# Transformer block in split precision: output weight fetches, stack reads and the second norm's variance moved between engines

**Profiler page.** One profiled execution on the slowest core, in us unless ns is written; L12 is line 12 of the kernel. 1 busy time (PEld: TensorE's weight loads), 2 busy tenths in 40 slices (PEclk: granted clock), 3 DMA queues, 4 the chain that ended last, 5 costly groups with the idle time before them and its releaser, 6 DMA issues.

```text
span 363.5 us, 6167 instructions; the slowest of 8 cores (360.8 to 363.5 us)
## 1 busy us (share of the span) xinstructions
PE 332.3 (91%) x2132; PEld 291.2 (80%) x2132; DVE 238.7 (66%) x473; ACT 204.4 (56%) x395; POOL 143.1 (39%) x153
## 2 busy tenths in 40 slices
PE   1789998999999999999969895999999999999990
PEld 1578886888888988898748674899999999999960
DVE  3586156566474757677656557999886776878355
ACT  1532154466554656778868673768675675765310
POOL 0669345936566556787987414100000000000021
PEclk9999999999999999999989999999999999999997
DMA  6993677768476484898787427999999988700003
GB/s 182 318 309 140 140 169 160 170 217 174 107 173 161 103 198 102 217 280 230 221 240 254 103 72 236 316 313 343 328 332 341 358 293 281 244 5 3 0 2 121
DMA packets 27148, 72.31 MB, mean 199 GB/s; under 512 B 5428, under 2 KB 10692, under 8 KB 24420
## 3 DMA queue, kind: packets, MB, share of 16 engines
q1 hardware_dynamic: 27112, 71.86, 68.5%
HBM read 64.51 MB, written 7.42 MB: 198 GB/s over the span
## 4 chain that ended last, share of the span: by engine, by line
PE 76%; DVE 7%; POOL 5%; issue 4%; ACT 4%; DMA 3%; DVEq 0%; ACTq 0%; POOLq 0%
PE bank L605 23%; PE bank L446 16%; PE bank L640 11%; PE bank L422 10%; PE bank L548 5%; PE bank L569 4%; PE bank L540 3%; PE bank L493 3%; POOL wv_lo L1142 2%; DMA w_raw<-in_w_qk 2%; DVE bn L861 2%; DVE probs L973 2%; ACT pt_hi L743 1%; DMA x_in<-in_x 1%; PE bank L455 1%
## 5 line engine op out<-in xcount | busy, mean ns | idle before, releaser
L1117 POOL TENSOR_TENSOR rstd<-var_eps,neg_half 128x1 f32<-128x1 f32 x10 | 5.5, 550 | 146.4 <-DVE var_eps L864 146.4
L735 ACT ACTIVATE probs<-probs,neg_max 128x256 f32<-128x256 f32 x64 | 39.3, 615 | 26.6 <-DVE neg_max L973 26.2
L954 DVE TENSOR_REDUCE w_max<-gu_raw 128x1 f32<-128x1024 int32 (+1 forms) x44 | 52.1, 1187 | 0.0
L1159 POOL TENSOR_SCALAR probs<-probs,p_inv 128x256 f32<-128x256 f32 x64 | 36.7, 586 | 34.8 <-DVE p_inv L994 34.6
L605 PE MATMUL bank<-yt_hi,gu_hi 128*128 128x256 f32 (+1 forms) x352 | 49.1, 283 | 0.7 <-ACT yt_hi L771 0.7
L605 PE MATMUL bank<-yt_lo,gu_hi 128*128 128x256 f32 (+1 forms) x352 | 49.1, 283 | 0.0
L605 PEld LDWEIGHTS bank<-yt_hi,gu_hi 128*128 128x128 f32 (+1 forms) x352 | 46.2, 188 | 2.6 <-ACT yt_hi L771 1.0
L759 ACT ACTIVATE gu_hi<-gu_raw 128x1024 fp32r<-128x1024 int32 (+1 forms) x44 | 44.9, 1030 | 0.7 <-DMA gu_raw<-in_w_gu 0.6
L605 PEld LDWEIGHTS bank<-yt_lo,gu_hi 128*128 128x128 f32 (+1 forms) x352 | 45.1, 189 | 0.0
L973 DVE CUSTOM_DVE_ANT_0 probs<-bank,mask 128x256 f32<-128x256 f32 x64 | 35.2, 553 | 13.6 <-PE bank L540 12.7
L1152 POOL TENSOR_TENSOR w_lo<-w_raw,w_hi 128x1024 fp32r<-128x1024 f32 x16 | 39.3, 2455 | 0.5
(11 more groups left out here) (97 smaller groups left out, 662.8 us busy)
## 6 DMA issues: line engine op xcount, KB each, us to landing
gu_raw<-in_w_gu SPq DMA_DIRECT2D x21, 1024.0 KB, 11.4
wd_raw<-in_w_down SPq DMA_DIRECT2D x21, 512.0 KB, 12.3
w_raw<-in_w_qk SPq DMA_DIRECT2D x16, 512.0 KB, 6.1
k_stack<-qk_dram SPq DMA_DIRECT2D x24, 256.0 KB, 6.8
wv_raw<-in_w_v SPq DMA_DIRECT2D x8, 512.0 KB, 12.1
qk_dram<-qk_parts SPq DMA_DIRECT2D x16, 256.0 KB, 4.6
wo_raw<-in_w_out SPq DMA_DIRECT2D x8, 512.0 KB, 7.3
q_stack<-qk_dram SPq DMA_DIRECT2D x24, 128.0 KB
```

What stands on the lines that cost most here:

```text
L735: nc.scalar.activation(pr, pr, ACT.Exp, bias=neg_max[:, m % 2, i:i + 1], scale=-1.0, accum_out=p_sum[:, m % 2, i:i + 1]).then_inc(exp_done, 1)
L954: nc.vector.tensor_reduce(top, src, AX.XY if w < 2 else AX.X, ALU.max, apply_absolute_value=True).then_inc(seen, 1)
L1159: nc.gpsimd.tensor_scalar(pr, pr, p_inv[:, n % 2, i:i + 1], 1.0, ALU.mult, ALU.mult).then_inc(p_scaled[i], 1)
```

**Timings so far.**

| what | value |
|---|---|
| time, median of 3 runs | 366.11 us (365.65 to 385.62) |
| the profiled execution | 365.66 us, span 363.5 us |
| spans of the eight cores | 360.8 to 363.5 us |
| busy share: TensorE, VectorE, ScalarE, GpSimd | 91%, 66%, 56%, 39% |
| TensorE busy in 80 to 140 us / 180 to 200 / 200 to 222 / 222 to 363 | 20.0 of 20 three times / 16.77 of 20 / 17.03 of 22 / 130.91 of 141 us |
| granted clock in the same stretches | 1.00 / 0.91 / 1.00 / 0.99 |
| start of the wide score reduction (VectorE, 128x512), heads 24 to 27 | 172.15, 176.24, 180.47, 184.58 us |
| k_stack reads, issue to landing, median | 6.8 us |
| q/k weight loads, issue to landing, median | 6.1 us |
| GpSimd's waits for the inverse sums ahead of scaling, between 84 and 146 us | 0.2 to 3.2 us |

**Task.**

```python
x = L0_attn_x                                    # (4, 512, 1024) float32
x = x + layernorm(attention(layernorm(x)))       # 32 heads of 32, causal, ALiBi; then @ w_out.T + b_out
x = x + layernorm(ffn(layernorm(x)))             # silu((y @ w_gate.T) * s_gate) * ((y @ w_up.T) * s_up) @ w_down.T * s_down
# layernorm: (x - mean) / sqrt(var + 1e-5) over the 1024 columns; INTER = 2752, integer weights
```

**Patch.** The queue of SyncE: output weight chunk c is fetched at head WO_LOAD[c], once the scores of the head before are done, and no longer one per head from head 18 on with every second one inside a stack's transfer. In the head loop the reads of a stack now stand ahead of the next q/k weight load; before the loop the load stands between the spills and the reads. ScalarE splits chunk c at head WO_SPLIT[c]. GpSimd scales head 0 ahead of the split of weight item 5, and the split before the loop is one item shorter.

The end of attention: the last head's output is added and split in two halves of 128 columns. The projection takes the last two chunks of row tile 0 earlier. The second normalization's variance comes from ScalarE: squares of x1 centred on the mean of the first half, with sums of both halves accumulated on VectorE by the addition itself; a small product of the two half sums corrects the centre. Row tile 0 is normalized one half on ScalarE and one on VectorE, row tile 1 wholly on VectorE. There are 12 warming matmuls where there were 16. In the diff the definitions of tiles and semaphores and two helpers of ScalarE that only moved (gu_high, wd_high) are left out.

```diff
...
 WO_EARLY = 2
-WO_FIRST = QK_DONE - 6
+WO_LOAD = (19, 21, 23, 24, 25, 26, 27, 28)
+WO_SPLIT = (22, 23, 25, 26, 27, 28, 29, 30)
 RING = 3
...
 LAG, LATE = 2, 8
-KEEP_WARM = 16
+KEEP_WARM = 12
+Y_ORDER = ((1, 0), (0, 1))
 EPS = 1e-5
...
             for item in range(PRE):
-                load_wqk(item + RING)
-                stack(item)
+                stack(item, [functools.partial(load_wqk, item + RING)])
             for m in range(HEADS):
-                def load_wo(c=m - WO_FIRST):
-                    if 0 <= c < KC:
-                        sp.wait_ge(v_done, 2 * TT)
-                        sp.dma_start(wo_raw[:, c, :], w_out[c]).then_inc(wo_loaded[c], 16)
                 item = (m + QK_LEAD) // ITEM_STEPS - 1
                 if m > 0 and m % ITEM_STEPS == 0 and item < 2 * GROUPS:
-                    loads = [functools.partial(load_wqk, item + RING)] if item + RING < 2 * GROUPS else []
-                    stack(item, loads + [load_wo])
-                else:
-                    load_wo()
+                    stack(item)
+                    if item + RING < 2 * GROUPS:
+                        load_wqk(item + RING)
+                if m in WO_LOAD:
+                    c = WO_LOAD.index(m)
+                    sp.wait_ge(v_done, 2 * TT)
+                    sp.wait_ge(scores_done, SLOTS * m)
+                    sp.dma_start(wo_raw[:, c, :], w_out[c]).then_inc(wo_loaded[c], 16)
             def load_hidden(run, j):
...
                 if c == KC - 1:
-                    pe.wait_ge(last_lo_ready, 1)
+                    pe.wait_ge(last_lo_ready, t + 1)
                 pe.wait_ge(wo_hi_ready, c + 1)
...
             ahead[HEADS] = [(1, 1, c) for c in range(2)]
-            ahead[HEADS + 1] = [(1, 1, c) for c in range(2, 4)]
-            ahead[LAST - 1] = [(0, 0, GROUPS - 2), (0, 1, GROUPS - 2), (1, 1, 4)] + [(0, n, GROUPS - 1) for n in range(OH)]
-            ahead[LAST - 1] += [(1, 0, GROUPS - 2), (1, 1, 5), (1, 1, GROUPS - 2)] + [(1, n, GROUPS - 1) for n in range(OH)]
+            ahead[HEADS + 1] = [(0, n, GROUPS - 2) for n in range(OH)]
+            ahead[LAST - 1] = [(1, 1, 2)] + [(0, n, GROUPS - 1) for n in range(OH)] + [(1, 0, c) for c in (GROUPS - 2, GROUPS - 1)]
+            ahead[LAST - 1] += [(1, 1, c) for c in range(3, GROUPS)]
             def fill(m, part):
...
                     pe.wait_ge(pt_lo_ready, SLOTS * HEADS)
-                    pe.wait_ge(o_added, HEADS)
+                    pe.wait_ge(o_added, HEADS + 1)
                 else:
                     pe.wait_ge(res_added, OH)
-                for c in range(KC):
-                    if c % 4 == 0:
-                        pe.wait_ge(y_ready[t], c // 4 + 1 if t == 0 else OH)
-                    tr = nc.tensor.transpose(y_banks[t][c // 4][:, c % 4 * P:c % 4 * P + P],
-                                             res[t][:, c * P:(c + 1) * P], ident[:])
-                    if c % 4 == 3:
-                        tr.then_inc(y_tr, 1)
+                for n in Y_ORDER[t]:
+                    pe.wait_ge(y_ready[t][n], 1)
+                    for c in range(4 * n, 4 * n + 4):
+                        tr = nc.tensor.transpose(y_banks[t][n][:, c % 4 * P:c % 4 * P + P],
+                                                 res[t][:, c * P:(c + 1) * P], ident[:])
+                    tr.then_inc(y_tr, 1)
             transpose_y(0)
...
                     wait(act, o_added, n)
-                    nc.scalar.activation(av_lo[0:HD, :], av_bank[HD:2 * HD, 0:QW], ACT.Copy).then_inc(av_lo_out, 1)
+                    for at in (slice(0, QW),) if n < HEADS - 1 else (slice(0, P), slice(P, QW)):
+                        nc.scalar.activation(av_lo[0:HD, at], av_bank[HD:2 * HD, at], ACT.Copy).then_inc(av_lo_out, 1)
                 item = (m + QK_LEAD) // ITEM_STEPS - 1
...
                     values_high(1, v // VP)
-                c = m - QK_DONE + WO_EARLY
-                if 0 <= c < KC:
+                if m in WO_SPLIT:
+                    c = WO_SPLIT.index(m)
                     act.wait_ge(wo_loaded[c], 16)
...
-            def y_high(t):
-                for k in range(2):
-                    act.wait_ge(y_tr, 2 * t + k + 1)
-                    src = y_banks[t][k][:].rearrange("p (c t) -> p c t", c=4)
-                    nc.scalar.activation(yt_hi[:, 4 * k:4 * k + 4, t * P:(t + 1) * P], src, ACT.Copy).then_inc(yt_hi_ready, 1)
+                if HEADS <= m < HEADS + 2:
+                    gu_high(0, 0, m - HEADS)
             def hidden_layer(run):
...
             last = slice((HPG - 1) * HD, P)
-            act.wait_ge(o_added, HEADS)
-            nc.scalar.activation(o_hi[last, GROUPS - 1, :], o_t[(GROUPS - 1) % 2][last, :], ACT.Copy).then_inc(last_hi_ready, 1)
-            for j in range(EARLY):
-                act.wait_ge(*((qk_done, 2 * GROUPS), (av_done, HEADS))[j])
-                for w in range(2):
-                    gu_high(0, j, w)
-                wd_high(0, j)
-            def normalized(t, n):
-                at, norm = slice(n * N, (n + 1) * N), (SECOND_NORM + SLOTS * t) % STATS
-                nc.scalar.activation(res[t][:, at], x1[t][:, at], ACT.Identity, bias=shift[:, 1, t:t + 1],
-                                     scale=rstd[:, norm:norm + 1]).then_inc(y_ready[t], 1)
-            act.wait_ge(res_added, OH)
+            for t in range(SLOTS):
+                at = slice(t * P, (t + 1) * P)
+                act.wait_ge(o_added, HEADS + t)
+                nc.scalar.activation(o_hi[last, GROUPS - 1, at], o_t[(GROUPS - 1) % 2][last, at], ACT.Copy).then_inc(last_hi_ready, 1)
+            act.wait_ge(av_done, HEADS)
+            for w in range(2):
+                gu_high(0, 1, w)
+            wd_high(0, 0)
+            def squared(t):
+                act.wait_ge(centre_ready, t + 1)
+                wait(act, x1_squared, OH * t)
+                for n in range(OH):
+                    act.wait_ge(res_added, OH * t + n + 1)
+                    nc.scalar.activation(squares[:, n, :], x1[t][:, n * N:(n + 1) * N], ACT.Square, bias=x1_centre[:, t:t + 1],
+                                         scale=DIM ** -0.5, accum_out=x1_square[:, t, n:n + 1]).then_inc(x1_squared, 1)
+            def y_high(t):
+                for k, n in enumerate(Y_ORDER[t]):
+                    act.wait_ge(y_tr, 2 * t + k + 1)
+                    src = y_banks[t][n][:].rearrange("p (c t) -> p c t", c=4)
+                    nc.scalar.activation(yt_hi[:, 4 * n:4 * n + 4, t * P:(t + 1) * P], src, ACT.Copy).then_inc(yt_hi_ready, 1)
+            squared(0)
+            wd_high(0, 1)
             act.wait_ge(y_shift_ready, 1)
-            for n in range(OH):
-                normalized(0, n)
+            norm = SECOND_NORM % STATS
+            nc.scalar.activation(res[0][:, 0:N], x1[0][:, 0:N], ACT.Identity, bias=shift[:, 1, 0:1],
+                                 scale=rstd[:, norm:norm + 1]).then_inc(y_ready[0][0], 1)
             y_high(0)
-            act.wait_ge(res_added, SLOTS * OH)
-            act.wait_ge(y_shift_ready, 2)
-            normalized(1, 1)
+            squared(1)
             y_high(1)
...
                     og, oh = divmod(n, HPG)
-                    dve.wait_ge(av_lo_out, n + 1)
                     wait(dve, o_lo_ready, og - 1)
-                    nc.vector.scalar_tensor_tensor(o_t[og % 2][oh * HD:(oh + 1) * HD, :], av_bank[0:HD, 0:QW], bias_v[:, n:n + 1],
-                                                   av_lo[0:HD, :], ALU.add, ALU.add).then_inc(o_added, 1)
+                    for k, at in enumerate((slice(0, QW),) if n < HEADS - 1 else (slice(0, P), slice(P, QW))):
+                        dve.wait_ge(av_lo_out, n + k + 1)
+                        nc.vector.scalar_tensor_tensor(o_t[og % 2][oh * HD:(oh + 1) * HD, at], av_bank[0:HD, at], bias_v[:, n:n + 1],
+                                                       av_lo[0:HD, at], ALU.add, ALU.add).then_inc(o_added, 1)
                 biased(1)
...
             last = slice((HPG - 1) * HD, P)
-            dve.wait_ge(last_hi_ready, 1)
-            nc.vector.tensor_tensor(o_lo[last, GROUPS - 1, :], o_t[(GROUPS - 1) % 2][last, :], o_hi[last, GROUPS - 1, :].bitcast(F32),
-                                    ALU.subtract).then_inc(last_lo_ready, 1)
-            def attention_norm(t):
-                return statistics([o_bank[t][n][:] for n in range(OH)], [(att_done, OH * t + n + 1) for n in range(OH)])
-            def residual(t, norm):
+            for t in range(SLOTS):
+                at = slice(t * P, (t + 1) * P)
+                dve.wait_ge(last_hi_ready, t + 1)
+                nc.vector.tensor_tensor(o_lo[last, GROUPS - 1, at], o_t[(GROUPS - 1) % 2][last, at], o_hi[last, GROUPS - 1, at].bitcast(F32),
+                                        ALU.subtract).then_inc(last_lo_ready, 1)
+            def attention_half(t, n, ahead):
+                dve.wait_ge(att_done, OH * t + n + 1)
```

(109 more changed lines are left out.)

**Outcome.** The kernel now needs 1.8% more time.

The changed kernel takes 373.44 us (median of 4 runs, 372.4 to 388.46) where the kernel before takes 366.84 us (median of 4; the table above has 3 of them); the ratio is 1.0182 with a 95% interval of 1.0113 to 1.025. It is slower, by about 6.6 us: the interval lies wholly above 1, though it does not decide whether the loss is more or less than 2%. The medians include runs in which the cores of one die ran at a lower clock; the ratios leave those out.

A forecast was written before the change was run, and what follows sets the result against it. TensorE fills heads 0 to 23; in heads 24 to 31 no engine is full, one head starting every 4.1 to 4.2 us. 366.1 - 1.5 + 0.3 - 1.5 = 363.4 us, less head 0's wait 363.0, range 359.8 to 365.8.

The forecast's parts named there:

- GpSimd's slack of 2 to 3 us per head: Heads 0 to 23: q/k weight loads go out some 3 to 5 us later, mostly hidden by GpSimd's slack; +0.3 us.
- head 0's wait: Start of the heads: a little comes off this wait, taking the forecast from 363.4 to 363.0 us.
- the stall at head 28: Heads 27 to 28: key stack late behind a spill sharing DMA engines with an output weight chunk; spreading chunks takes back 1.5 us.
- The end of attention and the norm: Output projection to gate/up: ScalarE's squares replace the statistics and tile 0's normalization is split; net -1.5 us.
- term of 0.9 us for the second square and the combining step: Second normalization: only the squares' second half and its small combining step follow the second addition, about 0.9 us.
- The strongest way to the other side: First gate/up passes slower after 12 warming matmuls, late q/k weights stall some heads: 368 us; no chance of its own.

**Why the prediction was wrong.**

The forecast was a gain of 3 us, to 363.0 us; measured were 373.44 us against 366.84, a ratio of 1.0182 (1.0113 to 1.025), so a loss of 6.6 us and 7.6 us above the range's upper end of 365.8.

The main cause is that the q/k weights were delivered to GpSimd's split too late, and the split was put in a worse place. The weight loads, issued behind the reads of the stacks (ahead of the loop between spills and reads), cost 4.0 us when they are the only change to the kernel before (369.31 against 365.33 us). GpSimd's new order, which scales head 0 before it splits weight item 5, costs 2.6 us as the only change (368.99 against 366.41). With both put back in the changed kernel it takes 366.64 instead of 373.44 us, 6.8 us less. Which of the two is the larger is not settled: their intervals overlap (ratios of 1.0063 to 1.0176 and 1.0043 to 1.0104), and with the loads already put back the order was worth 3.5 us (370.13 against 366.64). The later chunks of the output weight cost 2.2 us (366.64 us with them, 364.48 with the new end and norm alone), and the new end of attention and second norm gain 1.2 us (364.48 against 365.71). The four parts, 4.0 + 2.6 + 2.2 - 1.2, make 7.6 us, against the 6.6 measured; the parts need not add up.

Point by point:

- The prediction said that the q/k weight loads would go out 3 to 5 us later and that GpSimd's slack of 2 to 3 us per head would hide most of that, for +0.3 us. The first half was right: on core 7 one load went out 3.6 us later (1.1 us of it because the heads ran late already). The second half failed, and it is the costliest of the prediction's terms: it was worth 4.0 us as the only change. The slack was taken as 2 to 3 us for every head, from waits for the inverse sums of 0.2 to 3.2 us. On core 7 of the kernel before, the wait right behind a split was that long for five of nine weight items and 0.33 to 1.25 us for the other four. Where the weight arrives only as GpSimd wants it, lateness beyond that goes through the engine to the scaling behind it. Before, the split at 149.46 us had waited 1.34 us for its weight, and the scaling followed with 0.33 us idle. After, that wait grew to 5.11 us, TensorE waited 2.07 us for the scaled probabilities, and the two heads (19 and 20) started 8.6 us apart instead of 4.5. Over the eight cores that step runs from 4.5 to 8.6 us, so the slowest core pays more than the mean, and the time is that of the slowest. The Trainium skill, in "PSUM — Partial Sum Buffer", section "Engine vs sequencer instructions", has ScalarE's, VectorE's and GpSimd's queues as strict FIFO; by that rule the scaling cannot pass the split, and the trace agrees: the sums for it were ready at 151.87 us, and it began at 155.36 us, behind the split that had waited 5.11 us.
- The new order of GpSimd at head 0 was in the diff and got no term at all. It costs 2.6 us. Before, the split of item 5 (3.5 us) began at 58.83 us on core 4 and ran mostly within the wait for head 0's sums. With the new order alone GpSimd idled 9.25 us until those sums, and only then came the split and, as before, some 3.5 us of work for the projection's bias, all ahead of head 1's scaling: 69.02 us instead of 66.93. The 0.4 us that the prediction took off head 0's wait did come, as head 0 started 1.4 us sooner on the mean of the cores (56.3 against 57.7 us), but by head 3 it was lost: that started 2.4 us later. Scaling head 0 sooner is worth nothing, as TensorE next lacks head 1 (a wait of 1.52 us on that core).
- The prediction gave 1.5 us for the stall at head 28, from 5.62 us between two wide reductions less a usual step of 4.15. That stall was a real one, and with the late loads alone, chunks as before, the step from head 27 to 28 did fall, to 4.2 to 5.2 us from 4.2 to 7.6. What failed is that the spread of the chunks would take it back. On core 7 of the changed kernel head 28 no longer waited for its key stack, which landed at 189.45 us, but started at 193.57 us all the same. SyncE issues in order and was held at the last stack's spills, so four chunks went out within 1.7 us from 182.62 us on, ScalarE waited 2.05 us for the first of them, and the last chunk was split at head 30, ahead of the exponentials of head 31. Heads 25 to 31 take 25.7 us after and 24.6 before. In place of the 1.5 us of gain the chunks' part cost 2.2 us.
- The end of attention and the norm were forecast at -1.5 us and measured at -1.2 us in time, -1.8 us from head 31 to gate/up in the traces (29.5 to 27.7). This step was right in mechanism and nearly in size. Its term of 0.9 us for the second square and the combining step measured 1.1 us. The projection alone ends later against head 31 (17.9 us before, 18.9 with this part alone, 20.0 after); the norm makes up for it.
- The strongest way to the other side named late q/k weights and the clock in the first gate/up passes behind 12 warming matmuls, for 368 us. The chances had 0.91 for anything within 2% and 0.03 for slower by more, so they did not part a gain from a small loss. The weights were right and far too cheap. The clock was right on some cores: in the changed kernel the first 16 gate/up matmuls of core 7, its slowest core, took 3.68 us at a granted clock of 0.57, where they took 2.17 us before, and gate/up to the last matmul took 127.2 us instead of 125.8. It fell behind tile 1's transposes, which still ran at full speed (1.06 us for eight, as on core 4). The other seven cores lost nothing (125.7 us). With the new end and norm alone it was again one core, with 127.1 us. Of the four other kernels with the new end, two showed it on two and four cores and two on none; no core of the three kernels with the old end did. Whether it is the four warming matmuls that make the difference was not tried: no run changes their number alone. The clock also cost in the heads: behind 2.79 us of idle time six transposes took 1.79 us, and 0.81 us later, and the granted clock of that stretch was 0.88, between full speed (2.4 GHz) and its half (1.2 GHz).

What stays open: with late loads and late chunks, putting GpSimd's order back brought head 3 forward by 1.8 us in the trace of an execution of 368.58 us, while three others took 373.67 to 375.67 us (median of the four 373.84). So it is not shown that the order costs anything in the time while the loads are late. The chunks' own 2.2 us were measured only with the loads on time; with the loads and GpSimd's order as changed, putting the chunks' heads back gained nothing clear of noise (372.93 us).

**What to carry to other kernels.**

A wait of an in-order engine is slack only if what stands behind it is not wanted sooner than what it waits for; before a load is moved later, look at the instruction behind its consumer and at the load's own arrival against its first use, not at the engine's idle share. Work that fills the wait for a pipeline's first result should be left there: to serve that first result sooner helps only if it, and not the second, is what the next engine lacks. When one queue issues everything in order, a fetch tied to a step of the computation also waits for every earlier issue, so spreading fetches over steps can end in a burst. And a mean over the cores can hide what the slowest core pays: here the lower clock in the first gate/up passes, 1.4 us on core 7, is 0.1 us in the mean.

**What the runs showed of the hardware that was not expected.**

- How long a load of 512 KB takes to land differed with what was issued just ahead of it. The four q/k weight loads from 80 to 150 us that go with a key stack took 5.0 to 6.0 us (each a mean of the eight cores) with the stack's reads behind them in the kernel before, and 6.3 to 7.3 us with the reads ahead of them after the change. On core 7 the last of them took 6.2 and 7.5 us. With the loads late, the same step of the pipeline took 4.5 to 8.6 us on the eight cores; with them in time it took 4.5 us on every one.
- An addition that also accumulates its sum cost 0.73 us and 0.08 us for reading the accumulator, where two plain ones took 1.41 us together; ScalarE's square of 512 columns with a sum took 0.71 us and 0.19 us for the read. No table load of ScalarE stood ahead of the squares: there are two in the whole kernel, before and after, of 1.28 us each, the first at 0.7 us and the second behind gate/up's start. The Trainium skill, in "ScalarE: Activation LUTs", section "Table sets: the hidden batching unit", has cheap functions such as copy and identity in every set; the trace agrees for those two and shows the same for the square beside them.
- TensorE's granted clock fell on single cores at the start of gate/up, behind the same work and the same waits. In the changed kernel TensorE idled 1.46 us, did 1.06 us of transposes and idled 0.74 us on core 7 as on core 4. Its first 16 gate/up matmuls then took 3.68 us on core 7 (granted clock 0.57, near the lower level of 1.2 GHz) and 2.18 us on core 4 (1.00).
